# Deformable convolution and expert layer: column offsets convolved ahead of row offsets, group 2 transposed in half tiles, two operations moved one place later

### What does this kernel compute?

```python
x = x + conv_ref(ln_c(x), w_off, b_off, w_attn, b_attn, w_out, b_out)
t = to_tokens(x)
t = t + ffn_ref(ln_t(t), gate_w, gate_b, w1, w2, w3)

def conv_ref(x, ...):                  # G = 8 groups of channels, KK = 9 taps
    off = conv2d(x, w_off, b_off).reshape(B, G, KK, 2, H, W)
    attn = softmax(conv2d(x, w_attn, b_attn).reshape(B, G, KK, H, W), axis=2)
    py = base_y + off[:, :, :, 0]      # rows
    px = base_x + off[:, :, :, 1]      # columns
    samp = bilinear_sample(x, py, px)
    return einsum('bgnkhw,bgkhw,ognk->bohw', samp, attn, w_out) + b_out

def ffn_ref(x, ...):                   # E = 16 experts, 2 of them per token
    probs = softmax(x @ gate_w + gate_b)
    dispatch = top-2 of probs, divided by their sum
    return sum over e of dispatch[e] * ((silu(x @ w1[e]) * (x @ w2[e])) @ w3[e])
```

### What does the change do?

It has four parts.

- TensorE runs `conv_xl` ahead of `conv_pos` for both tiles. The weights of each are loaded by the queue that loaded the other's: `wxl` on SyncE's, `wp` on ScalarE's. VectorE takes the first columns and the first two softmax steps ahead of the row steps of chunk "a", and ScalarE takes the second part of the column hats ahead of the row steps of chunk "b".
- `SPLIT_GROUP` goes from 4 to 2: groups 2 and 3 are also transposed and copied out in halves.
- ScalarE's first use of silu, which loads its table, goes from the end of pass 7 of its loop over the groups to the end of pass 8, behind the copy of the first tile's normalised tokens.
- GpSimd's sum of expert step 3 waits in addition for the dispatch weights of the second tile.

```diff
--- before.py
+++ after.py
@@ -53,7 +53,7 @@
 WARM = (20, 2, 4, 4)
 WGT_BUFS = 4
 EVAC_BUFS = 4
-SPLIT_GROUP = 4
+SPLIT_GROUP = 2
 
 
 COL_PARTS = (((0, 2 * G), (2 * G, 6 * G), (6 * G, SAMPLES)), ((0, 3 * G), (3 * G, 6 * G), (6 * G, SAMPLES)))
@@ -309,8 +309,8 @@
         @block.sync
         def _(sp):
             sp.dma_start(x_tok[:], x_tokens).then_inc(s_x, 16)
-            sp.dma_start(wp[:], w_pos).then_inc(s_wp, 16)
-            sp.wait_ge(s_wxl, 16)
+            sp.dma_start(wxl[:], w_xl).then_inc(s_wxl, 16)
+            sp.wait_ge(s_wp, 16)
             sp.dma_start(w12[0:C], w1).then_inc(s_w1, 16)
             sp.dma_start(w12[C:P], w2).then_inc(s_w2, 16)
             sp.dma_start(wo[:], w_out).then_inc(s_wo, 16)
@@ -407,6 +407,8 @@
                 j = EXPERT_STEPS[q][0]
                 pool.wait_ge(s_acc, expert_reads(q + 1))
                 pool.wait_ge(s_total, {1: 0, 2: 2, 3: 3, 5: 5}[q])
+                if q == 3:
+                    pool.wait_ge(s_route[1], ROUTE["disp"])
                 nc.gpsimd.tensor_tensor(total[:, j], total[:, j], scaled[q % 2][:], ALU.add).then_inc(s_total, 1)
 
             def add_residual(j):
@@ -555,6 +557,7 @@
                 lo, hi = COL_PARTS[0][0]
                 cols = [P, hi - lo, W]
                 dve.wait_ge(s_xl, 1)
+                dve.wait_ge(s_cst, 16)
                 nc.vector.tensor_tensor(hcol[:, lo:hi, :], banks[:, XL_BANKS[0], lo:hi].unsqueeze(2).broadcast_to(cols),
                                         col_no.unsqueeze(1).broadcast_to(cols), ALU.subtract).then_inc(s_dcol_first, 1)
                 nc.vector.tensor_copy(px[:, 0], banks[:, XL_BANKS[0], 0:SAMPLES]).then_inc(s_px, 1)
@@ -651,11 +654,11 @@
                     nc.vector.tensor_tensor(disp[:, j], hotp[:, j, 0], hotp[:, j, 1], ALU.add).then_inc(done, 1)
 
             route_steps = list(ROUTE.value)
-            for step in ("beyond", "count", "trow", "drow", "arow", "hrow"):
-                rows("a", step)
             first_columns()
             soft(0, "amax")
             soft(0, "ash")
+            for step in ("beyond", "count", "trow", "drow", "arow", "hrow"):
+                rows("a", step)
             for step in ("beyond", "count", "trow", "drow"):
                 rows("b", step)
             row_weights(0)
@@ -773,7 +776,7 @@
         def _(act):
             act.dma_start(cst[:], small).then_inc(s_cst, 16)
             act.dma_start(img_c[C:C + GRID, :], positions).then_inc(s_grid, 16)
-            act.dma_start(wxl[:], w_xl).then_inc(s_wxl, 16)
+            act.dma_start(wp[:], w_pos).then_inc(s_wp, 16)
 
 
             act.wait_ge(s_xt, 1)
@@ -876,10 +879,10 @@
             exponentials(0)
             hat_columns(0, 0)
             copy_windows()
+            abs_columns(0, 1)
+            hat_columns(0, 1)
             row_weights("b")
             copy_centres()
-            abs_columns(0, 1)
-            hat_columns(0, 1)
             evacuate(0)
             evacuate(1)
             abs_columns(0, 2)
@@ -905,11 +908,10 @@
                 if n == 5:
                     tail(0)
                     tail_last(0)
-                if n == 7:
-
-                    nc.scalar.activation(silu_warm[:], cst[:, 0:1], ACT.Silu)
                 if n == 8:
                     y_first(0)
+
+                    nc.scalar.activation(silu_warm[:], cst[:, 0:1], ACT.Silu)
 
             def gate_hidden(q):
                 act.wait_ge(s_h, q + 1)
@@ -973,8 +975,8 @@
                     pe.wait_ge(s_wxl, 16)
                 conv(j, banks[:, XL_BANKS[j], 0:XL], wxl).then_inc(s_xl, 1)
 
+            conv_xl(0)
             conv_pos(0)
-            conv_xl(0)
 
             pe.wait_ge(s_sel, len(pieces))
             for n, (v, j, _) in enumerate(pieces):
@@ -983,8 +985,8 @@
                     last = nc.tensor.matmul(banks[half, WIN_BANK, C * v:C * (v + 1)], sel[:, n],
                                             xn[:, j, 0, :], start=(j == of[0]), stop=(j == of[-1]))
             last.then_inc(s_winp, 1)
+            conv_xl(1)
             conv_pos(1)
-            conv_xl(1)
             keep_warm(WARM[2])
 
             def transposes(u):
```

### What did one profiled run look like?

The page is one execution under the profiler, slowest core; times in us unless marked ns, Lnnn a source line. Parts: engine busy times, 40 slices in busy tenths (PEclk is TensorE's granted clock), DMA queues, the critical chain, the costliest instruction groups (busy, mean ns, idle before and its releaser), DMA issues.

```text
span 54.9 us, 2128 instructions; the slowest of 8 cores (54.5 to 54.9 us)
## 1 busy us (share of the span) xinstructions
PE 47.8 (87%) x848; PEld 40.8 (74%) x848; DVE 41.1 (75%) x148; ACT 29.1 (53%) x64; POOL 28.4 (52%) x43
## 2 busy tenths in 40 slices
PE   2999799979797999999999997799999999699500
PEld 1677599946776989898989985796988988578300
DVE  3854659998999689784671858969977999996860
ACT  0350402889999999945878389159043144212200
POOL 4339000929999799999990030030032674628200
PEclk9999999999999999999999999999999999999995
DMA  0593176999910000000000000000000000010001
GB/s 0 100 154 147 67 96 191 221 224 215 322 19 7 12 0 0 0 12 0 0 0 18 0 0 0 0 12 0 0 0 6 12 0 0 0 24 0 0 0 24
DMA packets 1553, 2.58 MB, mean 47 GB/s; under 512 B 772, under 2 KB 1160, under 8 KB 1416
## 3 DMA queue, kind: packets, MB, share of 16 engines
q1 hardware_dynamic: 1248, 2.07, 15.8%
q10 hardware_dynamic: 296, 0.39, 4.6%
HBM read 2.39 MB, written 0.07 MB: 45 GB/s over the span
## 4 chain that ended last, share of the span: by engine, by line
PE 62%; DVE 14%; ACT 13%; issue 5%; DVEq 0%
PE banks L1032 19%; PE banks L1095 12%; PE banks L935 8%; PE banks L1013 6%; PE banks L1000 5%; PE banks L1110 5%; ACT silu L919 3%; PE banks L1065 3%; ACT L910 2%; ACT wgt_t L823 2%; PE banks L962 2%; DVE partial L728 2%; DVE hid L697 1%; PE banks L1077 1%; DVE hrow L497 1%
## 5 line engine op out<-in xcount | busy, mean ns | idle before, releaser
L287 POOL TENSOR_TENSOR wgt<-wrow,hcol 128x1024 f32<-128x1024 f32 x7 | 13.3, 1931 | 0.4 <-DVE wrow L521 0.4
L588 DVE COPY_PREDICATED samp<-beyond,banks 128x128 f32<-128x128 uint32 x36 | 10.8, 303 | 3.6 <-ACT samp L806 2.6
L1032 PE MATMUL banks<-win,wgt_t 128*64 128x80 f32 x288 | 11.9, 236 | 0.3 <-ACT wgt_t L823 0.3
L1032 PEld LDWEIGHTS banks<-win,wgt_t 128*64 128x64 f32 x288 | 10.6, 137 | 1.4 <-issue 0.7
L919 ACT ACTIVATE silu<-banks 128x512 f32<-128x512 f32 (+1 forms) x9 | 5.0, 550 | 10.7 <-PE banks L1095 10.7
L1095 PE MATMUL banks<-y_ch,w12s 64*128 64x128 f32 x128 | 9.4, 284 | 0.0
L1095 PEld LDWEIGHTS banks<-y_ch,w12s 64*128 64x128 f32 x128 | 7.9, 187 | 0.4
L935 PE MATMUL banks<-warm 128*128 128x256 bf16 x30 | 6.1, 372 | 1.1 <-DVE warm L444 1.1
L362 POOL TENSOR_TENSOR hcol<-px,cst 128x384 f32<-128x384 f32 (+1 forms) x5 | 4.3, 882 | 4.9 <-DVE px L560 3.9
L697 DVE TENSOR_TENSOR hid<-silu,banks 128x512 f32<-128x512 f32 (+1 forms) x9 | 5.6, 625 | 1.6 <-ACT silu L919 1.5
L1110 PE MATMUL banks<-w3s,hid 128*64 128x64 f32 x128 | 5.7, 229 | 1.1 <-DVE hid L697 1.1
(11 more groups left out here) (110 smaller groups left out, 69.7 us busy)
## 6 DMA issues: line engine op xcount, KB each, us to landing
w12s<-in_w SPq DMA_DIRECT2D x2, 512.0 KB, 6.3
w3s<-in_w SPq DMA_DIRECT2D x1, 512.0 KB, 8.6
wxl<-in_w_xl ACTq DMA_DIRECT2D x1, 360.0 KB, 4.7
wp<-in_w_pos SPq DMA_DIRECT2D x1, 180.0 KB, 2.6
wo<-in_w_out SPq DMA_DIRECT2D x1, 160.0 KB, 6.8
x_tok<-in_x SPq DMA_DIRECT2D x1, 64.0 KB, 1.9
out_tokens<-result SPq DMA_DIRECT2D x2, 32.0 KB, 1.5
cst<-in_small ACTq DMA_DIRECT2D x1, 20.0 KB, 2.1
```

The lines of the kernel that those rows point to most:

```text
L287: return eng.tensor_tensor(wgt[n % WGT_BUFS][:, lo:hi], row_factors(units[0], units[-1] + 1).unsqueeze(3).broadcast_to(shape), hcol[:, s, ...
L588: nc.vector.copy_predicated(samp[:, 2 * n:2 * n + 2].rearrange("p u g c -> p (u g) c"), past[:, 2 * G * n:2 * G * (n + 1), v - 1].unsqueez ...
L1032: last = nc.tensor.matmul(slots[half, :, 0:CW], wgt_t[:, u % EVAC_BUFS, a, half], win[:, a], start=True, stop=True)
```

### How long did it take before?

| | before |
|---|---|
| time, median of 3 runs | 57.11 us (57.07 to 57.19) |
| the profiled execution's own time | 57.02 us |
| its span, slowest core | 54.9 us (cores 54.5 to 54.9) |
| PE busy | 47.8 us, 87% |
| DVE busy | 41.1 us, 75% |
| ACT busy | 29.1 us, 53% |
| POOL busy | 28.4 us, 52% |
| chain that ended last | PE 62%, DVE 14%, ACT 13%, issue 5% |

### What was expected?

Bounds: VectorE's steps and ScalarE's hats up to the first group, nearly saturated TensorE to 32 us, then TensorE and VectorE alternating. Terms +0.3 - 0.2 - 0.37, about -0.3 us, gave 56.8 us, range 56.4 to 57.3 us.

### Faster or slower?

The kernel now needs 1.2% more time.

| | before | after |
|---|---|---|
| time, median | 57.09 us (56.92 to 57.19) | 57.75 us (57.69 to 57.91) |
| ratio | | 1.0123, 95% interval 1.009 to 1.0156 |
| the profiled execution's own time | 57.02 us | 57.80 us |
| its span, slowest core | 54.9 us | 55.5 us |
| chain that ended last | PE 62%, DVE 14%, ACT 13% | PE 55%, DVE 23%, ACT 9% |

A few executions were slow (over 1.5% above the fastest of the same kernel, or with one die over 1% longer at a lower granted clock), and each time in these tables is the median of the others.

What follows compares the result with a forecast made beforehand.

Steps and rivals of the forecast that it cites:

- The longer first convolution: Front, TensorE: the column convolution, now first, takes about 0.5 us longer over twenty matmuls, so VectorE's list starts later.
- VectorE's list keeps its length: Front, VectorE: up to the first build the list only starts about 0.5 us later and gets no longer.
- A net loss of 0.3 us in the front: Front: builds, GpSimd's row factors and the first pick run about 0.5 us later; a net loss of 0.3 us is kept.
- half transposes of groups 2 and 3: Groups 2 and 3, TensorE: half transposes save about 0.35 us in each, yet the third window product already waited for a pick.
- ScalarE reaching its first copy earlier: Front, ScalarE: it reaches the first copy out of PSUM slightly earlier, but then waits for the transposes; no size given.
- The silu table: ScalarE, behind the first tile's token copy: the 1.28 us load hides under the first hidden products, gaining 0.2 us.
- The sum behind the routing: Second tile's routing: with GpSimd's sum behind it, VectorE's multiplication of one column saves 0.37 us.
- The sum of the terms: Whole kernel: front +0.3, silu table -0.2 and GpSimd's sum -0.37 make about -0.3 us.
- The slower side that the prediction named: VectorE's late list costs its full 0.5 us or more and the table load delays the first silu: 57.3 us; slower 0.22.
- the late table load: ScalarE: the moved silu table load delays the first silu, one half of the slower case of 57.3 us.

### Why was the prediction wrong?

The main cause of the outcome is the first tile's column convolution and column steps standing ahead of its row steps. With the row convolution and the row steps of the first tile first again, and their loads as before, the kernel took 56.99 us for 57.75; with the order of the whole front back, which is all the work up to the first groups, it took 56.88 us. The new order of the front therefore costs 0.87 us, and the delayed sum gives 0.39 back. In it two things delay VectorE's first builds, by 1.1 us in all: its list starts 0.55 us later, behind the longer convolution, and one operation of it takes 0.56 us more, as it stands still while GpSimd works.

- **The longer first convolution: right, slightly small.** The prediction put the later start of VectorE's list at 0.5 us. VectorE's list starts 0.93 to 0.94 us after the first matmul before, and now 1.48 to 1.50 us after it on seven of the cores and 1.61 on the slowest: about 0.55 us, and 0.67 on the slowest.
- **VectorE's list keeps its length: this step failed.** The prediction let the list up to the first build only start later. One operation of it, the absolute value of the row distances (its operands lie in SBUF, none in PSUM), takes 0.79 us for 0.23, on every core, because GpSimd's column distances, also SBUF to SBUF, now run at the same time. They start as soon as the column positions are copied, and those come first now. With GpSimd made to wait until VectorE's row steps were done, the operation took 0.22 us again and the time fell by 0.33 us to 57.42. The Trainium skill, "SBUF — State Buffer", section "SBUF: two separate sides", has this rule: a VectorE operation with two SBUF inputs and a GpSimd operation that reads SBUF exclude each other for a whole instruction. The trace agrees: the operation ended 0.09 us after GpSimd's, while the comparison and the reduction just ahead of it (0.21 and 0.22 us), one with an operand in PSUM and the other with a single input, kept their length beside it. The prediction had read such a collision in the routing of the second tile, where GpSimd's sum held a multiplication, and did not ask where the new order would make another.
- **A net loss of 0.3 us in the front: this step failed with it.** The prediction took the 0.5 us of delay down to 0.3, by half transposes of groups 2 and 3 and by ScalarE reaching its first copy earlier. The half transposes gave nothing. With them from group 4 on only, the kernel took 57.72 us for 57.75, and the fifth group's transposes began at 22.42 us for 22.40: half transposes wait for both of ScalarE's copies of the group before, whole ones for one, and they started 0.42 us later. ScalarE idled 0.76 us ahead of the row hats, for VectorE's row distances, where it had idled 0.18 us before. Behind the row hats it copies the second tile's column centres, for which GpSimd idled 2.89 us for 0.98. So the delay of one list passed to three engines, and the transposes of the fifth group begin 15.91 us after the first matmul for 14.89. The front cost 0.87 us. With the stall alone taken away, the fourth group began 13.28 us after the first matmul, for 13.81 in the changed kernel and 12.94 with the whole front back. So up to that group the stall makes 0.53 us and all the rest of the new order 0.34. The forecast 0.3 is close to that rest, but by luck, since one of its two reasons gave nothing; the stall is what it lacked.
- **The silu table: this step failed.** The prediction gave it 0.2 us. The token copy does come 0.27 us earlier, measured from the picks of group 7, but the first hidden products also wait for these picks and start 1.55 us after their beginning for 1.56. With the table back in its old place the kernel took 57.78 us for 57.75. The gain was on one of two waits that end together.
- **The sum behind the routing: right, with some luck.** Forecast 0.37 us, measured 0.39: without the added wait the kernel took 58.14 us for 57.75, and the multiplication of one column 0.53 us for 0.16. But from that multiplication to the dispatch weights it is 0.60 us now for 1.12 before, so the routing gained 0.52 us. The rest lies in the steps between, which the prediction didn't count, and the work behind took it up: the end came only 0.37 us earlier.
- **The sum of the terms.** Forecast +0.3 - 0.2 - 0.37, about -0.3 us; measured one by one +0.87 + 0 - 0.39, about +0.5 us, where the whole change is +0.66 us (57.75 for 57.09). Counted from the first matmul to VectorE's last operation, by the median of the cores, the parts close: +0.87 for the front, +0.03 for the half transposes, 0 for the silu table and -0.37 for the sum make +0.53, and the whole is +0.54. The slowest core adds 0.11 us by its own longer convolution. The slower side that the prediction named, a late VectorE list that passes on in full, is what happened, but by more than its 57.3 us; the late table load, its other half, held nothing, as the first silu still waited 0.23 us for TensorE behind it.

What stays open: the longer convolution was not tried alone, and neither was ScalarE's order. The wait that took the stall away made GpSimd late as well, so that TensorE waited 0.24 us for GpSimd's weights at the fifth group. The 0.33 us that it gave is therefore less than the stall is worth, and the split of the front's cost is read from traces up to the fourth group and not from times.

### What carries over to other kernels?

When steps of two independent chains are swapped on one engine, redraw what the other engines start on as well: here the swap released GpSimd 0.68 us earlier, counted from the first matmul, into the one VectorE operation of that list that stood still beside it. Count the full delay of the chain that comes later unless a row shows slack on every engine that it feeds. Before counting a gain on a wait, list all that the waiting instruction waits for: a wait that ends at the same moment takes the gain away.

### What did the runs show that had not been expected?

Shorter transposes can start later than longer ones: the halves of group 2 take 0.71 us of TensorE for 1.12 but began 0.42 us later, since they need both copies of the group before, and so the fifth group stood where it had stood.

With the column weights needed first, the first matmul waited for their load on some cores, though it was issued at 1.17 us for 1.77: 0.42 us on core 7 of the kernel after, and 0.70 us on the slowest core of the kernel with GpSimd's wait, where before it waited for the copies of the image (0.34 us). These first matmuls began at 6.07 and 6.46 us, no later than on other cores of the same runs (up to 6.49 us).

The first convolution took 1.45 us with 144 columns and 0.89 us with 72. In three of the five traces with 144 columns first, one or two cores took 0.11 to 0.18 us longer over it; in the three traces with 72 columns first no core did. On the slowest core of the kernel after the granted clock was 1.00 meanwhile. Why is not shown.
